# Early channel loads, one side copy for two halves, and eight output buffers in a two-layer convolution

### What is the reference?

```python
x = x + conv13x13_depthwise(group_norm(x), L0_conv_w)       # reflect padding
x = x + conv3x3(group_norm(x), binarize(L1_conv_weight)) + L1_conv_bias   # 8 -> 8 channels, edge padding
```

### Which lines change?

SyncE loads the first eight units by channel: one DMA brings one channel's rows of four units (8 windows, 16 partitions, 512 KB), 16 DMAs in all. Channels 0 to 6 of both groups of four are issued between m = 76 and m = 91 of the first layer, channel 7 at m = 92. Before, units 0 to 3 were loaded from m = 92 on, and units 4 to 7 behind the last tile's store. One DMA copies the sides of both halves, once the low half is there. The second layer has eight output buffers: five in buffers that are free by then, and the three tiles of `yst`; VectorE waits for the last tile stores only ahead of units 5 to 7. GpSimd no longer waits for the weights ahead of its second chunk. The rest of the diff places the buffers side by side.

```diff
-        yout = [yst[:, s * UC:(s + 1) * UC] for s in range(3)] + [mixed[:, 0:UC]]
+        yout = [mixed[:, 0:UC], halves[:, 4 * UC:6 * UC].bitcast(F32), sides[:, 0:2 * UC].bitcast(F32),
+                halves_y[:, 0:UC], both_weights[:, 0:2 * UC].bitcast(F32)]
+        FREE_OUT = len(yout)
+        yout += [yst[:, s * UC:(s + 1) * UC] for s in range(Y_TILES)]
+        NO = len(yout)
...
             def stack_side(m):
 
                 r = m % RING
-                sp.wait_ge(hi_ready, m + 1)
-                sp.dma_start(side_hi[r][P_HALF:P], hi[r][0:P_HALF, PS:]).then_inc(side_ready[r], 16)
                 sp.wait_ge(lo_ready, m + 1)
-                sp.dma_start(side_lo[r][P_HALF:P], lo[r][0:P_HALF, PS:]).then_inc(side_ready[r], 16)
+                sp.dma_start(side[r][P_HALF:P].rearrange("p (h e) -> p h e", h=2),
+                             both_halves[r][0:P_HALF, :, PS:]).then_inc(side_ready[r], 16)
...
+            def load_channel(bank, c):
+
+                q = (c * (H + Y1_GAP) + UN * STEP * bank) * W
+                src = bass.AP(y1.tensor, y1.offset + q, [[W, WIN], [STEP * W, UN], [1, W]])
+                dst = xs[2 * bank][c::C, 0:UN // 2 * UC].rearrange("q (w e) -> q w e", w=UN)
+                sp.dma_start(dst, src).then_inc(first_loaded[bank], 16)
+
             def load_unit(u):
 
                 s = u % UN
-                if u >= UN:
-                    sp.wait_ge(*unit_added(u - UN))
+                sp.wait_ge(*unit_added(u - UN))
...
-            LEAD_U = UN
-            FIRST_UNITS = range(PARTS * CHUNKS - LEAD, PARTS * CHUNKS)
+            EARLY = {PARTS * (CHUNKS - TILES) - 2 * LEAD + m: (1, m) for m in range(NCH - GROUP_CH)}
+            EARLY |= {PARTS * (CHUNKS - TILES) + m: (0, m) for m in range(NCH - GROUP_CH)}
+            LATE = PARTS * CHUNKS - LEAD
+            EARLY |= {LATE - 2: (0, NCH - 2), LATE - 1: (1, NCH - 2)}
             for m in range(-LEAD, PARTS * CHUNKS):
...
-                if m in FIRST_UNITS:
-
-                    sp.wait_ge(*tile_stored(CHUNKS - TILES))
-                    load_unit(FIRST_UNITS.index(m))
...
+                if m in EARLY:
+
+                    bank, c = EARLY[m]
+                    sp.wait_ge(signs_ready, 1)
+                    sp.wait_ge(*tile_stored(TILES * c))
+                    load_channel(bank, c)
+                if m == LATE:
+
+                    sp.wait_ge(*tile_stored(CHUNKS - TILES))
+                    for bank in range(2):
+                        load_channel(bank, NCH - 1)
             store_tile(CHUNKS - 1)
 
-            sp.wait_ge(signs_ready, 1)
-            for u in range(4, LEAD_U):
-                load_unit(u)
             for n in range(CHUNKS - Y_TILES, CHUNKS):
                 sp.wait_ge(*tile_stored(n))
-            for u in range(LEAD_U, UNITS):
+            for u in range(UN, UNITS):
                 load_unit(u)
...
             for n in range(CHUNKS):
-                if n == 1:
-
-                    pool.wait_ge(weights_ready, 1)
                 mix(n, DOWN)
...
-                pe.wait_ge(side_ready[r], 32 * (m // RING + 1))
+                pe.wait_ge(side_ready[r], 16 * (m // RING + 1))
...
-            for n in range(CHUNKS - Y_TILES, CHUNKS):
-
-                dve.wait_ge(*tile_stored(n))
             for u in range(UNITS):
                 if u + 2 < UNITS:
                     u_low_half(u + 2)
                 dve.wait_ge(u_conv_done, u + 1)
-                if u >= 4:
-                    dve.wait_ge(*unit_stored(u - 4))
+                if u >= NO:
+                    dve.wait_ge(*unit_stored(u - NO))
+                elif u >= FREE_OUT:
+
+                    dve.wait_ge(*tile_stored(CHUNKS - 1 - (CHUNKS - 1 - (u - FREE_OUT)) % Y_TILES))
```

More of the change, by code:

```diff
@@ L82, in build @@
     from contextlib import ExitStack
-    from concourse import mybir
+    from concourse import bass, mybir
     F32, F16 = mybir.dt.float32, mybir.dt.float16
@@ L111, in build @@
         PS = 4 * J_IN
-        side_hi = [sides[:, 2 * r * PS:(2 * r + 1) * PS] for r in range(RING)]
-        side_lo = [sides[:, (2 * r + 1) * PS:(2 * r + 2) * PS] for r in range(RING)]
-        half = [sb(f"half{s}", [P, PY]) for s in range(2)]
+        side = [sides[:, 2 * r * PS:2 * (r + 1) * PS] for r in range(RING)]
+        side_hi, side_lo = [s[:, 0:PS] for s in side], [s[:, PS:] for s in side]
+        both_halves = [halves[:, 2 * r * PX:2 * (r + 1) * PX].rearrange("p (h e) -> p h e", h=2) for r in range(RING)]
+        halves_y = sb("halves_y", [P, 2 * PY])
+        half = [halves_y[:, s * PY:(s + 1) * PY] for s in range(2)]
         square_buf = sb("square_buf", [P, 2 * PY], F16)
@@ L118, in build @@
         bandf = sb("bandf", [P, NB])
-        weights = [sb(f"weights{s}", [P, 2 * NW], F16) for s in range(2)]
+        both_weights = sb("both_weights", [P, 4 * NW], F16)
+        weights = [both_weights[:, s * 2 * NW:(s + 1) * 2 * NW] for s in range(2)]
         whi = [w[:, 0:NW] for w in weights]
         wlo = [w[:, NW:] for w in weights]
-        both = [w[:].rearrange("p (h n) -> p h n", h=2) for w in weights]
+        both = [w.rearrange("p (h n) -> p h n", h=2) for w in weights]
         ctr = sb("ctr", [P, 2 * P])
@@ L127, in build @@
         w0_first, w0_rest = [t.rearrange("p (c k) -> p c k", k=K0 * K0) for t in (
-            half[0][:, 0:GROUP_CH * K0 * K0], yst[:, 0:(NCH - GROUP_CH) * K0 * K0])]
+            halves_y[:, 0:GROUP_CH * K0 * K0], yst[:, 0:(NCH - GROUP_CH) * K0 * K0])]
         xbn = sb("xbn", [P, (2 * NBN + 1) * 6])
@@ L184, in build @@
         y_stored = [sem(f"y_stored{s}") for s in range(Y_TILES)]
+        first_loaded = [sem(f"first_loaded{b}") for b in range(2)]
         yin_loaded = [sem(f"yin_loaded{s}") for s in range(UN)]
@@ L192, in build @@
         added = [sem(f"added{s}") for s in range(UN)]
-        stored = [sem(f"stored{s}") for s in range(4)]
+        stored = [sem(f"stored{s}") for s in range(NO)]
         def part_rows(t):
@@ L215, in half_rows @@
         def half_rows(n):
-            return half[n % 2][:].rearrange("p (a j) -> p a j", j=J_OUT)
+            return half[n % 2].rearrange("p (a j) -> p a j", j=J_OUT)
         def sums(part):
@@ L236, in windows, with unit_loaded @@
             return range(min(2, NWIN - 2 * u))
+        def unit_loaded(u):
+            if u < UN:
+                return first_loaded[u // (UN // 2)], 16 * C
+            return yin_loaded[u % UN], 32 * (u // UN - 1) + 16 * len(windows(u))
         def unit_added(u):
@@ L242, in unit_stored @@
         def unit_stored(u):
-            twice = (u % 4 == 0) + (u == UNITS - 1)
-            return stored[u % 4], 16 * (u // 4 + 1 + twice)
+            twice = (u % NO == 0) + (u == UNITS - 1)
+            return stored[u % NO], 16 * (u // NO + 1 + twice)
         block = ctx.enter_context(nc.Block())
@@ L340, in _ @@
                         load_edge(g + 1)
+                if m in EARLY:
[7 more added lines that the diff above has]
+                        load_channel(bank, NCH - 1)
             store_tile(CHUNKS - 1)
-            sp.wait_ge(signs_ready, 1)
-            for u in range(4, LEAD_U):
-                load_unit(u)
             for n in range(CHUNKS - Y_TILES, CHUNKS):
                 sp.wait_ge(*tile_stored(n))
-            for u in range(LEAD_U, UNITS):
+            for u in range(UN, UNITS):
                 load_unit(u)
-            for s in range(4):
-                sp.wait_ge(*unit_stored(UNITS - 4 + (s - UNITS) % 4))
+            for u in range(UNITS - NO, UNITS):
+                sp.wait_ge(*unit_stored(u))
         @block.gpsimd
@@ L589, in split_unit @@
                 nw = len(windows(u))
-                act.wait_ge(yin_loaded[v], 32 * (u // UN) + 16 * nw)
+                act.wait_ge(*unit_loaded(u))
                 if u == 2:
@@ L627, in store_unit @@
                 act.wait_ge(*unit_added(u))
-                out, q = yout[u % 4], 2 * STEP * u + 1
+                out, q = yout[u % NO], 2 * STEP * u + 1
                 if u == 0:
@@ L635, in store_unit @@
                     act.dma_start(y2[q:q + 2 * STEP, :, :].rearrange("(w r) c e -> (r c) w e", w=2),
-                                 out[C:P - C, :].rearrange("p (w e) -> p w e", w=2)).then_inc(stored[u % 4], 16)
+                                 out[C:P - C, :].rearrange("p (w e) -> p w e", w=2)).then_inc(stored[u % NO], 16)
                 else:
@@ L641, in store_unit @@
                         act.dma_start(y2[q:H, :, cols].rearrange("r c e -> (r c) e"),
-                                     out[C:P, cols]).then_inc(stored[u % 4], 16)
+                                     out[C:P, cols]).then_inc(stored[u % NO], 16)
             act.wait_ge(vr_ready, 1)
@@ L646, in _ @@
             act.wait_ge(tables_ready, 1)
-            act.wait_ge(yin_loaded[0], 32)
+            act.wait_ge(*unit_loaded(0))
             for ws, cs in FIRST_PIECES:
@@ L651, in _ @@
             window_borders(0, 0, 2, first_split_ready)
```

(10 more changed lines are left out.)

### What did one profiled run look like?

One profiled execution on the slowest core, in us unless ns is written; L12 is line 12 of the kernel. 1 busy time (PEld: TensorE's weight loads), 2 busy tenths in 40 slices (PEclk: granted clock), 3 DMA queues, 4 the chain that ended last, 5 costly groups with the idle time before them and its releaser, 6 DMA issues.

```text
span 626.4 us, 8065 instructions; the slowest of 8 cores (618.5 to 626.4 us)
## 1 busy us (share of the span) xinstructions
PE 535.6 (85%) x2914; PEld 238.3 (38%) x2914; DVE 502.9 (80%) x583; ACT 410.2 (65%) x453; POOL 131.9 (21%) x69
## 2 busy tenths in 40 slices
PE   0029799999899999999999996879989798889896
PEld 0013234434344434334344442335444344444443
DVE  3687999889999799998799853688768676777684
ACT  0035767878777878786879773876676666676760
POOL 1026333434333434343434300000000000000000
PEclk9999999999999999999999999779999999999999
DMA  8983999999999999966474649999999999999987
GB/s 229 310 247 82 301 261 260 256 247 240 256 261 237 273 286 264 252 163 177 119 192 112 181 128 218 259 276 333 305 332 304 311 320 296 327 330 304 326 293 239
DMA packets 113132, 158.32 MB, mean 253 GB/s; under 512 B 7373, under 2 KB 86093, under 8 KB 113093
## 3 DMA queue, kind: packets, MB, share of 16 engines
q1 hardware_dynamic: 104160, 124.26, 75.1%
q10 hardware_dynamic: 8933, 33.56, 14.0%
HBM read 77.90 MB, written 67.11 MB: 231 GB/s over the span
## 4 chain that ended last, share of the span: by engine, by line
PE 45%; DMA 30%; DVE 9%; SPq 7%; ACT 4%; issue 4%; POOL 1%; DVEq 0%; ACTq 0%; POOLq 0%
PE acc L401 32%; DMA x<-y 22%; PE acc L417 8%; SPq L292 4%; DMA x<-in_xb 3%; PE acc L482 3%; DVE halves L762 3%; DMA sides<-halves 3%; DVE yst L851 2%; SPq L253 2%; DVE xbn L683 2%; ACT halves L596 2%; DMA y<-yst 2%; ACT x L601 1%; DVE yst L775 1%
## 5 line engine op out<-in xcount | busy, mean ns | idle before, releaser
L401 PE MATMUL acc<-halves,weights 128*128 128x512 f16 x1152 | 264.3, 385 | 8.9 <-DVE weights L755 5.6
L482 PE MATMUL acc<-x,sign 128*128 128x512 f16 x584 | 179.9, 391 | 27.5 <-ACT x L622 20.5
L401 PEld LDWEIGHTS acc<-halves,weights 128*128 128x128 f16 x1152 | 109.3, 99 | 158.4 <-issue 29.2
L834 DVE TENSOR_TENSOR x<-halves,x 128x2048 f16<-128x2048 f32 (+2 forms) x39 | 84.1, 2157 | 52.9 <-ACT x L601 46.7
L596 ACT ACTIVATE halves<-x,shift_n,gain_y 128x2048 f32<-128x2048 f32 (+1 forms) x35 | 72.4, 2069 | 62.0 <-DMA x<-y 62.0
L762 DVE SCALAR_TENSOR_TENSOR halves<-x,gain,halves 128x1040 f16<-128x1040 f32 x64 | 96.2, 1503 | 20.2 <-ACT halves L526 20.1
L366 POOL TENSOR_TENSOR mixed<-x 128x1040 f32<-128x1040 f32 x32 | 65.6, 2049 | 142.3 <-DVE halves L762 127.0
L683 DVE BATCH_NORM_STATS2 xbn<-x 128x6 f32<-128x508 f32 (+1 forms) x128 | 79.1, 667 | 15.5 <-DMA x<-in_xb 15.3
L775 DVE SCALAR_TENSOR_TENSOR yst<-acc,unscale,half 128x1024 f32<-128x1024 f32 x64 | 81.7, 1276 | 11.3 <-issue 6.0
L482 PEld LDWEIGHTS acc<-x,sign 128*128 128x128 f16 x584 | 53.5, 99 | 82.0 <-ACT x L622 27.3
L534 ACT ACTIVATE half<-acc,level,unscale 128x1024 f32<-128x1024 f32 x32 | 38.5, 1204 | 67.9 <-PE acc L401 34.8
(11 more groups left out here) (83 smaller groups left out, 351.4 us busy)
## 6 DMA issues: line engine op xcount, KB each, us to landing
x<-y SPq DMA_DIRECT2D x73, 512.0 KB, 24.4
y<-yst SPq DMA_DIRECT2D x32, 1024.0 KB, 8.3
x<-in_xb SPq DMA_DIRECT2D x56, 520.0 KB, 7.0
y<-yst ACTq DMA_DIRECT2D x26, 896.0 KB, 11.8
sides<-halves SPq DMA_DIRECT2D x192, 65.0 KB, 4.9
y<-mixed ACTq DMA_DIRECT2D x9, 896.0 KB, 12.5
x<-in_xb SPq DMA_DIRECT2D x8, 585.0 KB, 7.6
bandf<-in_band SPq DMA_DIRECT2D x8, 384.0 KB, 6.2
```

The source lines that it names most:

```text
L401: mm = nc.tensor.matmul(sums(part)[:, a:a + 4, :], wt[k % 2][:, w:w + P], part_rows(src[r])[:, a:a + 4, j:j + J_OUT], start=starts and j = ...
L482: mm = nc.tensor.matmul(out, wt, src[:, c0 + tap - 1:c1 + tap - 1, 1:1 + J_OUT], start=first, stop=last)
L834: nc.vector.tensor_tensor(dst[:, ws, 1, cs, 1:1 + J_OUT], src, dst[:, ws, 0, cs, 1:1 + J_OUT], ALU.subtract).then_inc(ready, 1)
```

### How long did it take before?

| what | value |
|---|---|
| time, median of 3 runs (lowest to highest) | 628.91 us (628.51 to 629.08) |
| profiled execution: its time, its span (core 7) | 628.22 us, 626.4 us |
| TensorE busy, share of the span | 535.6 us, 85% |
| VectorE busy | 502.9 us, 80% |
| ScalarE busy | 410.2 us, 65% |
| GpSimd busy | 131.9 us, 21% |
| DMA moved, mean rate | 158.32 MB, 253 GB/s |
| chain that ended last: TensorE, DMA, VectorE | 45%, 30%, 9% |
| ScalarE's idle time before its unit normalisation (L596), for unit loads | 62.0 us |
| side copies: number, size, median from issue to landing | 192, 65.0 KB, 4.9 us |
| unit loads: number, size, median from issue to landing | 73, 512.0 KB, 24.4 us |

### What happened to the run time?

The kernel now needs 1.2% less time.

The changed kernel takes 621.46 us (619.99 to 624.12, 5 runs) against 628.91 us: a ratio of 0.9876, 95% interval 0.9853 to 0.9899, 7.8 us of 628.9 us. The forecast was 611 us, with a range from 603 to 620 us.

A forecast was written before the change was run, and what follows sets the result against it. The second layer was taken as bound by DMA, the first by TensorE. Sum: 628.9 - 18 (second layer) - 2 (head) + 2 (TensorE waits) = 611 us, range 603 to 620 us.

The forecast's parts named there:

- the size, 18 us: Second layer: moving 7.3 MB of loads earlier, worth 23 us at 317 GB/s, was entered as 18 us saved.
- the second layer is bound by DMA at 317 GB/s: Second layer: 30.4 MB of loads and 33.5 MB of stores remain from near 400 us, taking 202 us.
- 5 us of tail: End of the second layer: the last 27 us run at 242 GB/s, losing some 5 us, which stay.
- the first addition is near 400 us: Start of second layer: five free output buffers move VectorE's first addition from 407.87 to near 400 us.
- Idle DMA ahead of the addition: Around 390 to 400 us: DMA engines idle for some time, since unit 8 loads only after unit 0 is added.
- the early loads fit into the stretch with a DMA share of 0.59: First layer: early loads share a queue with side copies, which have about 13 us of lead; 2 us of TensorE waits charged.
- the way to slower: First layer: 14 early loads hold up side copies and tile stores; TensorE stands 1.7 us each, 24 us, 635 us; slower 0.06.
- GpSimd's second mix without its wait for the weights brings 2 us: Head: VectorE's 4.31 us of waiting behind GpSimd's second mix shrink, perhaps 2 us, less what the engines cost each other.
- one side copy for both halves in place of two changes little: Side copies: merging two into one changes little, since the later half was the one waited for.
- five outputs that no store holds bring the addition forward: Start of second layer: VectorE's 6.05 us wait for the last tile stores goes, putting the first addition near 400 us.

### Why was the prediction wrong?

The change makes the kernel faster, by a ratio of 0.9876 (7.8 us of 628.9 us), and the direction was forecast; the size, 18 us, was not. The main cause of the gain being so small is that the second layer's DMA work cannot go on from where the early loads end, and that the early loads themselves put off the moment from which it can. All eight unit buffers are full by then, and the load of unit 8 waits for the first addition of the second layer. From 400 us until that addition has ended, at 410.8 us on the slowest core, the DMA engines are busy 0.17 of the time; from there all cores need 204 to 209 us, DMA-bound, to their end. The forecast had the addition near 400 us; the 10.8 us by which it came later are about the 10.5 us by which the time was missed. With two more unit buffers, whose 2.1 MB load in that hole, the ratio falls to 0.977: 6.7 us more.

Point by point:

- **Forecast: the second layer is bound by DMA at 317 GB/s, and 64 MB behind the first addition take 202 us and 5 us of tail.** Right: 208.5 us on the slowest core, at 314 GB/s. (For the tail the rows before, 242 in place of 317 GB/s in the last 26 us, give 6 us.)
- **Forecast: the first addition is near 400 us, and the span ends near 607 to 609 us.** This is the step that failed. The addition ran from 408.42 to 410.8 us. Part of it was careless arithmetic on rows that were there: before, the addition started at 407.87 us and took 2.34 us, so taking 6.05 us of waiting away puts its end at 404.2 us, not at 400. The rest is almost all that the first layer ended later: VectorE's reduction behind its last rows stood at 393.0 us, for 387.35 us on the slowest core before. Idle DMA ahead of the addition was foreseen; its price was set too low.
- **Forecast: the early loads fit into the stretch with a DMA share of 0.59, for a charge of 2 us.** Wrong in size. The loads were priced at 317 GB/s, which is the mean of loads and stores; what the trace shows from 330 to 380 us is 4.67 MB more for 24.9 us more of all engines, 188 GB/s. The share rose from 0.55 to 1.05, the copies of the "sides" that TensorE needs landed in 7.8 us for 2.0, and TensorE waited 5.6 us for them on the slowest core. On three cores the clock granted to TensorE also fell behind such a stop, on core 1 to 0.50 from 350 to 355 us, where 24 matmuls took 7.40 us for 5.39. On two of eight cores the first layer ended no later than before or only 0.4 us later; on core 1 it was 8.3 us. With an eighth of the early bytes the first layer ended at 381.7 to 384.6 us on every core, for 385.7 to 393.4 us with all of them, and the ratio was 0.9792, 5.3 us better than the change, although the DMA engines then idled longer. The forecast had named early loads that hold up the side copies as the way to slower, at 24 us; it came, at 5.3 us.
- **Forecast: GpSimd's second mix without its wait for the weights brings 2 us.** Right in kind and a little low: taken out alone, in the kernel before, the wait is worth a ratio of 0.9949, 3.2 us. The loss beside it, which the forecast had not priced, was there too: two small VectorE instructions took 2.41 us for 0.61 us, ending with GpSimd's second mix (43.5 us). The Trainium skill, "SBUF — State Buffer", section "SBUF: two separate sides", says that VectorE with two SBUF inputs and GpSimd share a port pair of which one holds the whole for an instruction while the other stops, if the GpSimd instruction reads SBUF; the trace agrees, since 41.24 + 2.41 us lies 0.1 us behind the mix's end.
- **Forecast: one side copy for both halves in place of two changes little.** Right: alone it measured 0.9994 (0.9981 to 1.0007).
- **Forecast: five outputs that no store holds bring the addition forward.** Not needed: with four outputs and the wait for the tile stores put back, the changed kernel measured 0.9868. The 6.05 us of waiting go away because fewer unit loads stand ahead of the last tile's store: before, it was issued at 394.96 us and waited for until 405.66 us; in the changed kernel the DMA engines have nothing left to move at 404 us, before the addition.

With the units loaded as late as before and all else changed the ratio is 0.995, that of GpSimd's wait alone. So of the 7.8 us some 3 come from GpSimd's wait and some 4.7 ((0.995 - 0.9876) x 628.9) from the channel loads, for which 18 us were forecast. The traces of the two kernels, from two chips, show what the channel loads exchange: with them the cores need 204 to 209 us behind the first addition in place of 212 to 217, but that addition starts at 401.1 to 409.1 us in place of 397.5 to 399.8.

What stays open is why the early loads run at so low a rate. From 380 to 388 us of the changed kernel's trace the DMA share is 1.03 at 197 GB/s, in the kernel before from 388 to 394 us, where it loads by unit, 1.04 at 238 GB/s. The Trainium skill, "SBUF — State Buffer", section "Door 1: The DMA port swizzle (why `[64,N]` ≈ `[32,N]`)", lets the partition number choose the port; the 16 partitions of one channel, every eighth one, would by its formula reach 8 of 16 ports, and 8 ports carry about 218 GB/s by its table: an estimate. No run here separates that from other causes.

### What carries over to other kernels?

Moving transfers ahead of a DMA-bound stage paid here only as far as the stage could keep the DMA engines at work from then on: look for the buffer that must come free before the next transfer can start, and count the idle time up to it. Price a transfer at the rate of its own kind, by its queue's share of time in the trace, and count what it holds up in its queue in the stage that takes it in. In a change of several parts, run each small part alone: here a wait taken from an engine with little to do was worth two fifths of the gain.

### What did the runs show of the hardware?

Loads and stores cost the DMA engines different times per byte in the second layer. The queues of the kernel before from 440 to 600 us (packets, MB, share of 16 engines' time), loads first, stores second:

```profile
q1 hardware_dynamic: 7424, 27.03, 63.5%
q10 hardware_dynamic: 6171, 23.61, 36.3%
```

27.03 MB in 0.635 x 160 us are 266 GB/s, 23.61 MB in 0.363 x 160 us are 406 GB/s. The 317 GB/s used for everything in the forecast is their mixture.

A stop of a few microseconds can cost TensorE more than itself: on one core the granted clock was 0.50 from 350 to 355 us behind a stop of 3.7 us, and 24 matmuls took 7.40 us in place of 5.39.
